# Seven products in place of eight on half of the contraction, with the low parts of the weights on GpSimd

### What does this kernel compute?

```python
# x (8, 512, 2048), weight (16, 2048, 2048), conv_w (1, 1, 5), all float32
def _L0_cond_ref(x, adapter_ids, weight):
    w = weight[adapter_ids]
    return jnp.einsum('bsi,boi->bso', x, w)

def _L1_cond_ref(x, length, conv_w):
    mask = (jnp.arange(T)[None, :] < length[:, None]).astype(x.dtype)
    denom = length.astype(x.dtype)[:, None]
    y = jnp.einsum('bet,bt->be', x, mask) / denom
    yc = lax.conv_general_dilated(y[:, None, :], conv_w, window_strides=(1,), padding=[(2, 2)], ...)[:, 0, :]
    gate = jax.nn.sigmoid(yc)
    return x * gate[:, :, None]

x = x + _L0_cond_ref(x, itok_B_0_15, L0_cond_weight)
x = x + _L1_cond_ref(x, itok_B_9_3973, L1_cond_conv_w)
```

### What was edited?

The contraction is cut in halves. On one half ("C" units) the product is formed as before. On the other half ("P" units) the product of 512 rows by a pair of chunks (1024 columns) is seen as 2 x 2 blocks, and made with seven block products in place of eight (Strassen's scheme in Winograd's form). Its sums of x blocks (S1 to S4) are made once a batch and its sums of weight blocks (T1 to T4) once a pair, by VectorE. Partial sums are shared between accumulators and added to `x1` in nine reads a pair.

The weights' high and low parts no longer stay in SBUF by slices: they pass through a ring of three slots, one slot for a unit of 128 x 1024, 22 units a pair and 16 pairs in all. TensorE multiplies a C unit with 24 matmuls and a P unit with 12; in either the passes with the high part of w come first and the third with the low part last. GpSimd makes the low part of every weight unit (`ON_DVE` is empty) and three of the low parts of x in a batch. Loads are in pieces of 1 MB through three buffers, all pieces of a chunk are turned before its first unit is rounded, and the loops over batches are unrolled. The full row sums that need no mask are taken by ScalarE. The last batch's gate is no longer applied by tile.

```diff
--- before.py
+++ after.py
...
+ORDER = [("C", 0, 0), ("C", 0, 1), ("C", 0, 2), ("C", 0, 3), ("P", 2, 0), ("P", 2, 1),
+         ("P", 1, 0), ("P", 1, 1), ("P", 5, 0), ("P", 5, 1), ("C", 1, 0), ("P", 6, 0), ("P", 6, 1),
+         ("C", 1, 1), ("P", 3, 0), ("P", 3, 1), ("P", 7, 0), ("P", 7, 1), ("C", 1, 2), ("C", 1, 3),
+         ("P", 4, 0), ("P", 4, 1)]
+UNITS = len(ORDER)
+UNIT = {u: i for i, u in enumerate(ORDER)}
+RING = 3
+ON_DVE = []
...
+BETA, CL, GAMMA, EPS = range(4)
+READS = ["cl21", "g11", "s1", "e1", "s2", "s3", "e12", "cl22", "b21"]
...
+AREA = {2: (0, 1), 1: (2, 3), 5: (4, 5), 6: (7, 6), 3: (8, 9), 7: (10, 11), 4: (12, 13)}
+A11, A12, A21, A22 = 4, 5, 6, 7
+S1, S2, S3, S4 = 8, 6, 11, 9
...
+    PAIRS = CHUNKS // 2
+    N = B * PAIRS
+    PAIR_COLS = 2 * ROWS
+    ZS = 4
+    RAWS = 3
...
+    for z in range(ZS):
+        pieces += [("x", 0, z), ("w", 0, 0, z)]
+    for n in range(N):
+        pieces += [("w", n, 1, z) for z in range(ZS)]
+        if n % PAIRS == PAIRS - 1 and n + 1 < N:
+            pieces += [("x", n // PAIRS + 1, z) for z in range(ZS)]
+        if n + 1 < N:
+            pieces += [("w", n + 1, 0, z) for z in range(ZS)]
...
-        raw = [sb(f"raw{i}", [P, RB, PCOLS]) for i in range(2)]
-        x_hi = sb("x_hi", [P, SLICES, ROWS], F32R)
-        x_lo = sb("x_lo", [P, SLICES, ROWS], F32R)
-        w_hi = sb("w_hi", [P, SLICES, ROWS], F32R)
-        w_lo = sb("w_lo", [P, SLICES, ROWS], F32R)
...
+        xs = sb("xs", [P, 14, 4, HALF], F32R)
+        xc_hi = sb("xc_hi", [P, 8, ROWS], F32R)
+        xc_lo = sb("xc_lo", [P, 8, ROWS], F32R)
+        ring_hi = sb("ring_hi", [P, RING, 2 * ROWS], F32R)
+        ring_lo = sb("ring_lo", [P, RING, 2 * ROWS], F32R)
+        wblk = sb("wblk", [P, 4, 4, ROWS])
+        wcl = sb("wcl", [P, 8, ROWS])
+        raw = [sb(f"raw{i}", [P, ZS, ROWS]) for i in range(RAWS)]
...
+        SLOT_OF = {2: 1, 1: 0, 5: 0, 6: 0, 3: 3, 7: 2, 4: 3}
...
+        def unit_source(u):
+            if u[0] == "C":
+                return wcl[:, 2 * u[2]:2 * u[2] + 2, :].rearrange("p k o -> p (k o)")
+            return wblk_half(SLOT_OF[u[1]], u[2])
...
+            def load(name, source):
+                s = PIECE[name]
+                if s >= RAWS:
+                    sp.wait_ge(turned, 2 * (s - RAWS + 1))
                 for q in range(QUADS):
...
+                for z in range(ZS):
+                    load_w(n, 1, z, adapter)
+                if p == 0:
+                    load_residual(b, 0)
+                if p == PAIRS - 1 and n + 1 < N:
+                    for z in range(ZS):
+                        load_x(b + 1, z)
+                    adapter = adapter_of(b + 1)
+                if n + 1 < N:
+                    for z in range(RAWS):
+                        load_w(n + 1, 0, z, adapter)
+                if p == 0:
+                    load_residual(b, 1)
+                if n + 1 < N:
+                    for z in range(RAWS, ZS):
+                        load_w(n + 1, 0, z, adapter)
...
+            def turn(name, to, g):
+                s = PIECE[name]
+                dve.wait_ge(raw_loaded[s % RAWS], LOAD_INC * (s // RAWS + 1))
+                nc.vector.transpose(to.rearrange("p t (c b) -> p t c b", b=BLK),
+                                    raw[s % RAWS][:, :, g * HALF:(g + 1) * HALF].rearrange(
+                                        "p c (t i) -> p t c i", i=BLK)).then_inc(turned, 1)
+            def turn_w(n, c, z):
+                cols = slice(z * P, (z + 1) * P)
+                turn(("w", n, c, z), wblk[:, 2 * c:2 * c + 2].rearrange("p s j o -> p (s j) o")[:, :, cols], 0)
+                turn(("w", n, c, z), wcl[:, :, cols], 1)
+            def turn_chunk(n, c):
+                if c == 1:
+                    dve.wait_ge(lo_pool, pool_los(n, ("C", 0, 3)))
+                    if n > 0:
...
+                elif n > 0:
+                    dve.wait_ge(lo_pool, pool_los(n - 1, ("C", 1, 3)))
+                    dve.wait_ge(t_made, ts_made(n - 1, 4, 1))
+                for z in range(ZS):
+                    turn_w(n, c, z)
+            def turn_x(b, z):
+                before = PAIRS * b - 1
+                if b > 0:
+                    dve.wait_ge(unit_used, used(before, ("P", 6, 1) if z >= ZS // 2 else ("P", 5, 1)))
+                rows = slice(z % 2 * P, (z % 2 + 1) * P)
+                at = A21 if z >= ZS // 2 else A11
+                turn(("x", b, z), xs32[:, at:at + 2].rearrange("p a j r -> p (a j) r")[:, :, rows], 0)
+                turn(("x", b, z), xs32[:, 0:4].rearrange("p a j r -> p (a j r)").rearrange(
+                    "p (k r) -> p k r", r=ROWS)[:, :, z * P:(z + 1) * P], 1)
...
+            def lo_plain_x(b, u):
+                dve.wait_ge(x_hi_ready, x_his(b, ("u", u)))
+                ks = slice(2 * u, 2 * u + 2)
+                nc.vector.tensor_tensor(xc_lo[:, ks, :].rearrange("p k r -> p (k r)"), x_staged(u),
+                                        xc_hi[:, ks, :].rearrange("p k r -> p (k r)").bitcast(F32),
+                                        ALU.subtract).then_inc(x_lo_dve, 1)
...
+            def make_s1(b):
+                if b > 0:
+                    dve.wait_ge(unit_used, used(PAIRS * b - 1, ("P", 3, 1)))
+                dve.wait_ge(turned, 2 * (PIECE[("x", b, ZS - 1)] + 1))
+                sum_x(b, "S1", A21, A22, ALU.add)
+            def make_s234(b):
+                if b > 0:
+                    dve.wait_ge(unit_used, used(PAIRS * b - 1, ("P", 7, 1)))
+                sum_x(b, "S3", A11, A21, ALU.subtract)
+                dve.wait_ge(s_made, sums_made(b, "S3"))
+                sum_x(b, "S2", S1, A11, ALU.subtract)
+                dve.wait_ge(s_made, sums_made(b, "S2"))
+                sum_x(b, "S4", A12, S2, ALU.subtract)
+            def make_t(n, r, v):
+                to, a, c = {1: (0, 2, 0), 2: (0, 3, 0), 3: (2, 3, 2), 4: (3, 1, 0)}[r]
+                nc.vector.tensor_tensor(wblk_half(to, v), wblk_half(a, v), wblk_half(c, v),
+                                        ALU.subtract).then_inc(t_made, 1)
+            def make_t1(n, v):
...
+            def make_t2(n, v):
+                dve.wait_ge(lo_pool, pool_los(n, ("P", 5, v)))
+                make_t(n, 2, v)
...
+            def add(n, name, acc, h, c, after=None):
+                p = n % PAIRS
+                dve.wait_ge(residual_loaded[p][h], (n // PAIRS + 1) * 16)
+                if after is not None:
+                    dve.wait_ge(acc_read, reads(n, after))
+                part_of = x1[:, 2 * h:2 * h + 2, chunk_cols(n, c)]
+                nc.vector.tensor_tensor(part_of, psum[:, acc], part_of, ALU.add).then_inc(acc_read, 1)
...
+            for n in range(N):
+                b, p = n // PAIRS, n % PAIRS
+                ahead = p == PAIRS - 1 and n + 1 < N
+                if n > 0:
+                    finish_pair(n - 1)
+                if p == 0:
+                    if b > 0:
+                        lo_plain_x(b, 3)
+                    make_s234(b)
+                turn_chunk(n, 1)
+                if p == 0:
+                    dve.wait_ge(x_lo_pool, x_los_pool(b, ("P", 2)))
+                    dve.wait_ge(s_made, sums_made(b, "S4"))
+                    lo_x(b, 5, S1)
+                add_cl21(n)
+                make_t1(n, 0)
+                make_t1(n, 1)
+                add_g11(n)
+                make_t2(n, 0)
+                add_s1(n)
+                make_t2(n, 1)
+                if p == 0:
+                    lo_x(b, 6, S2)
+                add_e1(n)
+                make_t3(n, 0)
+                make_t3(n, 1)
+                if p == 0:
+                    lo_x(b, 3, S4)
+                    lo_x(b, 7, S3)
+                if ahead:
+                    for z in range(ZS // 2):
+                        turn_x(b + 1, z)
+                add_s2(n)
+                if ahead:
+                    for z in range(ZS // 2, ZS):
+                        turn_x(b + 1, z)
+                make_t4(n, 0)
+                make_t4(n, 1)
+                if ahead:
+                    lo_plain_x(b + 1, 0)
+                    lo_plain_x(b + 1, 1)
+                    make_s1(b + 1)
+                add_s3(n)
+                if n + 1 < N:
+                    turn_chunk(n + 1, 0)
+                add_e12(n)
+                add_cl22(n)
+                if p == PAIRS - 1:
+                    masked_sums(b, range(2), "e12")
+                if ahead:
+                    lo_plain_x(b + 1, 2)
+            finish_pair(N - 1)
...
+                               ).then_inc(x_hi_ready, 1)
+            def round_x(r, source):
+                nc.scalar.copy(area(AREA[r][0]), area32(source)).then_inc(x_hi_ready, 1)
+            def round_x2(b):
+                act.wait_ge(x_lo_dve, x_los_dve(b, ("u", 0)))
+                round_x(2, A12)
+            def round_x1(b):
+                act.wait_ge(x_lo_dve, x_los_dve(b, ("u", 2)))
+                round_x(1, A11)
...
+                    round_x1(b)
```

(163 more changed lines are left out.)

603 lines of the change are left out of this document (330 added, 273 removed).

### Where does the old version spend its time?

The page is one execution under the profiler, slowest core; times in us unless marked ns, Lnnn a source line. Parts: engine busy times, 40 slices in busy tenths (PEclk is TensorE's granted clock), DMA queues, the critical chain, the costliest instruction groups (busy, mean ns, idle before and its releaser), DMA issues.

```text
span 1431.6 us, 19355 instructions
## 1 busy us (share of the span) xinstructions
PE 1402.4 (98%) x6204; PEld 1161.7 (81%) x6204; DVE 713.6 (50%) x1190; ACT 486.0 (34%) x790; POOL 660.4 (46%) x520
## 2 busy tenths in 40 slices
PE   5999999999999999999999999999999999999997
PEld 4888888888888888888888888888888888888885
DVE  5755645266542565426554364544446355462631
ACT  3332325143351333523235222352223432251411
POOL 3566425284252732546325563255533465352830
PEclk9999999999999999999999999999999999999999
DMA  9898268984589856897668976589766896569702
GB/s 198 167 243 156 60 118 176 293 168 86 117 211 256 161 102 117 231 242 142 115 115 252 214 152 116 116 269 198 143 117 117 266 200 121 117 147 285 155 1 117
DMA packets 210006, 235.44 MB, mean 164 GB/s; under 512 B 6690, under 2 KB 178722, under 8 KB 209442
## 3 DMA queue, kind: packets, MB, share of 16 engines
q1 hardware_dynamic: 194450, 202.40, 67.9%
q10 hardware_dynamic: 15504, 32.51, 6.0%
HBM read 201.33 MB, written 33.55 MB: 164 GB/s over the span
## 4 chain that ended last, share of the span: by engine, by line
PE 95%; issue 3%; POOL 2%; ACT 0%; DVE 0%; POOLq 0%
PE psum L468 32%; PE psum L469 31%; PE psum L470 31%; POOL w_lo L442 2%; ACT x L424 0%; PE psum L477 0%; PE psum L478 0%; PE psum L476 0%; DVE masked L311 0%; DVE x L301 0%; PE psum L487 0%; PE psum L486 0%; PE psum L485 0%; POOLq L441 0%; POOL distance L432 0%
## 5 line engine op out<-in xcount | busy, mean ns | idle before, releaser
L442 POOL TENSOR_TENSOR w_lo<-turned,w_hi 128x512 fp32r<-128x512 f32 x512 | 659.0, 1316 | 717.9 <-ACT w_hi L371 717.9
L468 PE MATMUL psum<-w_hi,x_hi 128*128 128x512 f32 x2048 | 798.8, 390 | 18.4 <-DVE x_lo L276 17.8
L469 PE MATMUL psum<-w_lo,x_hi 128*128 128x512 f32 x2048 | 797.6, 389 | 0.0
L470 PE MATMUL psum<-w_hi,x_lo 128*128 128x512 f32 x2048 | 797.4, 389 | 0.0
L259 DVE STREAM_TRANSPOSE turned<-raw 128x512 f32<-128x512 f32 x640 | 435.0, 700 | 667.2 <-DMA raw<-weight 292.2
L371 ACT CAST w_hi<-turned 128x512 fp32r<-128x512 f32 x512 | 316.3, 620 | 616.0 <-DVE turned L259 614.9
L468 PEld LDWEIGHTS psum<-w_hi,x_hi 128*128 128x128 f32 x2048 | 385.1, 188 | 98.6 <-POOL w_lo L442 18.8
L470 PEld LDWEIGHTS psum<-w_hi,x_lo 128*128 128x128 f32 x2048 | 385.0, 188 | 80.4
L469 PEld LDWEIGHTS psum<-w_lo,x_hi 128*128 128x128 f32 x2048 | 385.1, 188 | 78.9
L371 ACT CAST x_hi<-turned 128x512 fp32r<-128x512 f32 x128 | 79.7, 623 | 215.2 <-DVE turned L259 215.2
L311 DVE SCALAR_TENSOR_TENSOR masked<-column,len_f,x 128x512 bf16<-128x512 f32 x128 | 114.8, 913 | 0.1
(11 more groups left out here) (30 smaller groups left out, 31.7 us busy)
## 6 DMA issues: line engine op xcount, KB each, us to landing
raw<-weight SPq DMA_DIRECT2D x248, 512.0 KB, 10.7
x<-x SPq DMA_DIRECT2D x32, 1024.0 KB, 8.5
out<-x ACTq DMA_DIRECT2D x31, 1024.0 KB, 6.0
raw<-x SPq DMA_DIRECT2D x56, 512.0 KB, 7.5
raw<-x SPq DMA_DIRECT2D x16, 256.0 KB, 6.3
raw<-weight SPq DMA_DIRECT2D x16, 256.0 KB, 7.4
out<-x SPq DMA_DIRECT2D x1, 1024.0 KB, 4.0
len_i<-lengths ACTq DMA_DIRECT2D x1, 4.0 KB, 2.9
```

The lines of the kernel that those rows point to most:

```text
L442: nc.gpsimd.tensor_tensor(w_lo[:, k, :], turned_w(m, k)[:, :], w_hi[:, k, :].bitcast(F32), ALU.subtract).then_inc(w_lo_ready, 1)
L468: nc.tensor.matmul(acc, x_hi[:, k, rows], w_hi[:, k, :], start=(k == 0), stop=False)
L469: nc.tensor.matmul(acc, x_hi[:, k, rows], w_lo[:, k, :], start=False, stop=False)
L470: return nc.tensor.matmul(acc, x_lo[:, k, rows], w_hi[:, k, :], start=False, stop=(k == SLICES - 1))
```

### What were the times without the change?

| what | before |
|---|---|
| median of 3 runs | 1436.47 us (1434.94 to 1438.6) |
| the profiled execution's own time | 1433.38 us |
| its span in the trace | 1431.6 us |
| TensorE matmul busy | 1402.4 us (98%), 6204 instructions |
| VectorE busy | 713.6 us (50%) |
| ScalarE busy | 486.0 us (34%) |
| GpSimd busy | 660.4 us (46%), 520 instructions |
| moved by DMA | 235.44 MB, mean 164 GB/s |
| chain of work that ended last | TensorE 95%, issue 3%, GpSimd 2% |

### What did the forecast say?

The prediction took TensorE, never idle from 100 to 1400 us, to bound the kernel: 1436.5 - 87 (fewer matmuls) + 19 (start) + 8 (end) + 12 (stalls) = 1388 us, range 1368 to 1418.

### Faster or slower?

Slower: a run takes 7.6% more time than it did.

The changed kernel takes 1546.43 us (median of 4 runs, 1542.41 to 1547.11) against 1436.38 us before: a ratio of 1.076, 95% interval 1.074 to 1.078. It is slower by 110 us.

What follows compares the result with a forecast made beforehand.

Steps and rivals of the forecast that it cites:

- 384 matmuls fewer, 87 us: On TensorE: a pair of chunks takes 360 matmuls for 384, so 5760 for 6144, 87 us off the path.
- The start, 19 us more: Before the first matmul: 8.4 MB of loads take about 32 us, so it stands near 37 us instead of 18.
- The end, 8 us more: After the last product: the last batch's gate waits for it, then eight scalings and four stores follow, +8 us.
- GpSimd keeps just ahead of TensorE: In a P unit: GpSimd needs 2.6 us for its low part, TensorE 2.7 us; GpSimd some 70% busy in all.
- VectorE's order is tight but holds: Between product 7 and the next pair's first unit: VectorE needs 15 to 16 us, TensorE's 72 matmuls take 16.3 us.
- only 12 us of stalls are added: On TensorE: small stalls at changes of pair and of batch, about 12 us in all.
- its way to slower: Busier VectorE slows GpSimd's subtraction by a third, P units take 3.5 us there, 75 us lost: 1463 us; slower 0.05.
- one row: Profile row of the kernel before: with VectorE 83% busy, a GpSimd subtraction still took 14.08 / 11 = 1.28 us.
- 15 to 16 us to VectorE's work between the last products of two pairs: On VectorE before the next pair's first unit: one add, four pieces turned at 2 x 1.4 us, two adds.

### Why was the prediction wrong?

It said 1388 us, and 1546 were measured. Step by step:

- **384 matmuls fewer, 87 us.** Right: 5760 for 6144, each 0.227 us in an undisturbed stream, 87 us off the path.
- **The start, 19 us more.** Mis-sized: the first matmul moved from 17.8 to 46.4 us, 29 us more. The 8.4 MB ahead of it were taken at 243 to 293 GB/s, the fullest slices of the page before; through three buffers of 1 MB the changed kernel moved 203 GB/s in its first 40 us.
- **The end, 8 us more.** Right: 8.7 us.
- **GpSimd keeps just ahead of TensorE, VectorE's order is tight but holds, so only 12 us of stalls are added.** This step failed, and it is the miss. It took the operations of both engines at their times in the trace of before, 1.3 us for a 128 x 512 subtraction of GpSimd and 1.4 us for a 128 x 1024 operation of VectorE, as if the two engines could work side by side. 163 us more than before were lost between the first and the last matmul: 122 of the 172 us as standstills, 48 as matmuls that came at the lower clock or were otherwise spread, next to 9 us in all before.

**The main cause.** GpSimd's subtractions and VectorE's operations with two inputs in SBUF hold each other up. A sum of weight blocks on VectorE takes 1.21 us with GpSimd idle and 2.60 us with it subtracting; GpSimd's low part takes 2.4 us alone and up to 3.4 us beside such a sum. The change made both sorts larger at once: 160 sums of 128 x 1024 on VectorE, and 376 subtractions of 2.4 us on GpSimd. With the 160 sums replaced by turns of the same length, which have one input and are not held up, the kernel took 1447 us, 99 less, and the loss fell from 172 to 73 us. With GpSimd's low parts of the weights cut to a sixteenth it took 1388.5 us, and the untouched sums of weight blocks fell back from 2.09 to 1.22 us. That last run came out where the prediction stood, by luck: its start was 10 us later than predicted, and its loss of 15 us, some 5 more than before where 12 more were predicted, was reached only with most of GpSimd's work left out.

The Trainium skill says this in "SBUF — State Buffer", section "Who interferes with whom": a VectorE instruction with two SBUF inputs contends with a GpSimd instruction that reads SBUF, and one with at most one SBUF input, outside the two-port modes, does not. The trace agrees on each kind: two inputs 1.21 us alone and 2.60 us beside GpSimd, turns 1.22 and 1.21 us, reads from PSUM 1.21 and 1.21 us. It also calls the shared port pair an exclusive lock; the 3.4 us that a pair takes in alternation, next to 2.4 + 1.2 us alone, nearly fit that.

**How the prediction came past it.** It named the danger, a GpSimd slowed by a busier VectorE, as its way to slower, and put it aside with one row: between 25 and 50 us of the kernel before VectorE was 83% busy and a subtraction of GpSimd took 1.28 us. That row has the load of VectorE, not its kind. In that stretch 14.5 of VectorE's 20.7 us were turns, and its 11 subtractions fell almost wholly between those of GpSimd (one at 30.66 to 31.35 us, GpSimd's from 29.49 to 30.79 and from 31.46). The trace of before did carry the sign: the masked sum had a mean of 913 ns where its least was 734 and its most 2474, and GpSimd's subtraction had a least of 1269 and a most of 1761 ns. It also looked at the slowed GpSimd alone, with TensorE waiting for its low parts; the matmuls waited 10.9 us for those. The greater harm was on VectorE, whose two-input operations lost about 245 us, and in whose queue the reads that free the accumulators stand behind them; for these the matmuls waited 55 us.

**The second cause is the late fourth piece.** A chunk is turned from four pieces through three buffers, so the fourth is asked for when the first is turned, and a load of weights takes 8.3 us from issue to landing (median); VectorE waited 132 us for weights. With only a quarter of each piece loaded the kernel took 1488 us, 58 less, with the sums still at 2.2 us. With that and the sums replaced by turns it took 1411 us. The prediction gave 15 to 16 us to VectorE's work between the last products of two pairs, the turns of four pieces among it, but no wait for the last piece: about 3 us most times and 4 to 8 us where a new batch begins. The late piece costs much only beside GpSimd's full low parts: with these cut to a sixteenth VectorE still waited 111 us for weights, and 15 us were lost in all.

**What it was not.** The ring of three slots, through which the weights' high and low parts pass, and the order of work by themselves: with turned sums and quarter loads together only 36 us were lost. Nor is it cured by a smaller share for GpSimd: with 4 of the 22 low parts of a pair given to VectorE the kernel took 1590 us, 43 more; TensorE's matmuls then waited 32 us for them, in VectorE's queue. Another place for them in that queue was not tried. The lower clock is a consequence: it came only after TensorE had stood, and with GpSimd's work cut there was none between the first and the last matmul.

What stays open: how the 59 us between the run with turned sums (1447 us) and the run with small low parts (1388.5 us) divide between further holding and GpSimd's own 2.4 us. With VectorE's low parts of plain x and masked sums mostly left out as well, the kernel with turned sums took 1412 us, but that also took plain work off VectorE. The last 24 us hold GpSimd's own duration and the 32 low parts of x blocks that VectorE still made beside it (2.3 us each).

### What carries over to other kernels?

Before moving elementwise work to GpSimd, list VectorE's operations by how many inputs they read from SBUF. Where one with two meets a subtraction of GpSimd, the pair takes 3.4 us here, nearly the sum of 2.4 and 1.2 us, and it counts on both engines, so the free time of the two adds up to less than it seems. Look for it by comparing the least and the mean of such a group, or its mean with that of a one-input operation of the same size. And when a change takes TensorE's slack away, cost the queue in which the accumulators' reads stand, with each wait for a load, since the stops here also brought stretches at half clock.

### What did the runs show of the hardware that was not expected?

- Alternating pairs of held operations are recorded long on both sides: 3.4 us on VectorE for 1.2 us of work and 3.3 to 3.4 us on GpSimd for 2.4. VectorE's 69% busy holds about 245 us, 16% of the span, in which it waited.
- A small operation can wait for a whole large one: with the masked sums cut to 32 columns, they took 0.25 us with GpSimd idle (18 of them) and 1.86 us beside its subtractions (14), more than the 0.75 us of one of 512 columns with GpSimd idle. Of VectorE's low parts cut to 64 columns, 7 of 28 took 2.45 us and the others 0.18 to 0.28.
- The standstills cost more than their length: 122 us of them came with 48 us of matmuls further apart than 0.3 us, the clock being at 1.2 GHz for 89 us. Two stretches of the changed kernel, one around a change of batch and one without a stop (length, busy PE, PEld, DVE, ACT, POOL, then clock, DMA share, GB/s):

```profile
786.00:812.00 26.00, 23.49 (x92) 18.95 (x93) 25.36 (x22) 14.48 (x20) 20.31 (x8) 0.87 0.50 124
859.00:876.00 17.00, 17.00 (x77) 14.08 (x76) 8.01 (x7) 5.28 (x5) 12.67 (x6) 1.00 0.20 49
```

In the first a matmul comes every 0.283 us on average, stops included (26.00 / 92), at a mean clock of 0.87; in the second every 0.227 us at 1.00 (75 start within the 17 us; the view's 77 count those cut by its edges). VectorE is busy for all but 0.6 us of the first.
